# Batched 64 x 64 inner products: high and low part side by side on TensorE's stationary side, quarters summed on the other engines

**Trace summary.** How to read it: one execution, slowest core, us unless ns; L and a number is a source line. 1 busy time by engine, 2 the same in 40 slices (tenths; PEclk the granted TensorE clock), 3 DMA queues, 4 the chain that set the end, 5 groups by cost and what they waited for, 6 DMA issues and landing times.

```text
span 612.5 us, 9091 instructions
## 1 busy us (share of the span) xinstructions
PE 595.4 (97%) x3082; PEld 507.3 (83%) x3082; DVE 456.5 (75%) x1025; ACT 246.6 (40%) x421; POOL 118.6 (19%) x116
## 2 busy tenths in 40 slices
PE   9999999999999999999999999999999999999963
PEld 7888888888888888888888888888888888888852
DVE  4834777777787787778777777778777877878685
ACT  4633344443343434343344434434344434335232
POOL 1303021030403112040313103040311204030011
PEclk9999999999999999999999999999999999999986
DMA  9994103619091552809073371809055280203011
GB/s 291 176 155 56 14 1 125 82 68 137 0 194 11 157 48 74 132 25 181 0 178 28 132 74 68 137 0 199 7 162 44 87 119 36 101 0 139 1 69 69
DMA packets 152241, 54.73 MB, mean 89 GB/s; under 512 B 133796, under 2 KB 133796, under 8 KB 152228
## 3 DMA queue, kind: packets, MB, share of 16 engines
q1 hardware_dynamic: 152064, 54.54, 44.4%
q10 hardware_dynamic: 164, 0.03, 0.0%
HBM read 37.78 MB, written 16.78 MB: 89 GB/s over the span
## 4 chain that ended last, share of the span: by engine, by line
PE 95%; DVE 4%; ACT 0%; issue 0%; POOL 0%; DVEq 0%
PE ring L874 63%; PE p_bank L781 15%; PE o_bank L781 7%; PE ring L803 3%; PE pt_bank L899 2%; PE rk_bank L781 2%; PE rk_bank L912 1%; DVE stats L678 1%; DVE x_res L673 1%; PE p_bank L809 1%; PE pt_bank L781 0%; DVE s_sb L586 0%; ACT x_res L426 0%; DVE u_lo L490 0%; DVE mean_var L689 0%
## 5 line engine op out<-in xcount | busy, mean ns | idle before, releaser
L326 POOL TENSOR_TENSOR xt_lo<-xt_raw,xt_hi 128x512 fp32r<-128x512 f32 x64 | 82.1, 1295 | 323.5 <-ACT xt_hi L393 323.4
L874 PE MATMUL ring<-xt_hi,tri_lo 128*128 128x512 f32 x320 | 124.6, 389 | 0.0
L874 PE MATMUL ring<-xt_hi,tri_hi 128*128 128x512 f32 x320 | 124.5, 389 | 0.0
L874 PE MATMUL ring<-xt_lo,tri_hi 128*128 128x512 f32 x320 | 124.5, 389 | 0.0
L357 ACT CAST y_hi<-ring 128x512 fp32r<-128x512 f32 x128 | 75.2, 588 | 108.2 <-PE ring L874 105.1
L490 DVE TENSOR_TENSOR y_lo<-ring,y_hi 128x512 fp32r<-128x512 f32 x128 | 88.5, 692 | 33.1 <-ACT y_hi L357 27.4
L874 PE MATMUL ring<-wvo_hi,xt_hi 128*128 128x512 f32 x256 | 102.9, 402 | 0.0
L874 PE MATMUL ring<-wvo_hi,xt_lo 128*128 128x512 f32 x256 | 100.4, 392 | 0.0
L874 PE MATMUL ring<-wvo_lo,xt_hi 128*128 128x512 f32 x256 | 99.9, 390 | 0.0
L781 PE MATMUL p_bank<-y_hi,xt_hi 128*128 128x256 f32 x256 | 73.7, 288 | 0.0
L781 PE MATMUL p_bank<-y_hi,xt_lo 128*128 128x256 f32 x256 | 72.3, 282 | 0.0
(11 more groups left out here) (158 smaller groups left out, 856.7 us busy)
## 6 DMA issues: line engine op xcount, KB each, us to landing
x_in<-in_x_dram SPq DMA_DIRECT2D x64, 256.0 KB, 6.7
x_res<-in_x_dram SPq DMA_DIRECT2D x16, 1024.0 KB, 5.4
out_dram<-x_res SPq DMA_DIRECT2D x64, 256.0 KB, 2.0
x_res<-in_L_gnn_W_lang_dram SPq DMA_DIRECT2D x4, 256.0 KB, 3.8
w_o_raw<-in_L_gnn_W_O_dram SPq DMA_DIRECT2D x4, 256.0 KB, 5.4
x_res<-in_L_gnn_W_grav_dram SPq DMA_DIRECT2D x4, 256.0 KB, 6.0
x_in<-in_L_gnn_W_V_dram SPq DMA_DIRECT2D x4, 256.0 KB, 6.9
mask<-in_adj_dram ACTq DMA_DIRECT2D x2, 16.0 KB, 5.6
```

The lines of the kernel that those rows point to most:

```text
L326: nc.gpsimd.tensor_tensor(xt_lo[parity][:, c, :], xt_raw[:, c, :], xt_hi[parity][:, c, :], ALU.subtract).then_inc(xt_lo_done, 1)
L874: done = nc.tensor.matmul(dst[:], lhs_t, rhs, start=m == 0, stop=m == len(terms) - 1)
```

**Old kernel.**

| what | value |
|---|---|
| median of three runs | 614.3 us |
| lowest, highest | 614.12, 614.67 us |
| profiled execution, its span | 614.37 us, 612.5 us |
| busy: PE, DVE, ACT, POOL | 595.4, 456.5, 246.6, 118.6 us |
| granted TensorE clock, mean of the span | 0.988 of full speed |
| PE's waits for DVE's `k_sb` (tail), `kt_lo`, `s_sb` | 5.3, 1.4, 1.1 us, each once |

**Task.**

```python
z_l, z_g, v = (einsum('bnd,ed->bne', x, W) for W in (W_lang, W_grav, W_V))
zn  = z_l / max(norm(z_l), EPS)
A_l = max(zn @ zn^T, 0) * not_eye                      # per batch, 64 x 64
d2  = max(sq + sq^T - 2 * z_g @ z_g^T, 0)
A_g = exp(-d2 / (2 * sigma^2)) * not_eye
K   = w_l * row_norm(A_l * adj) + (1 - w_l) * row_norm(A_g * adj)
out = layernorm(x + (K @ v) @ W_O^T)
```

**Modification.**

`P` of one 128-token tile was 12 matmuls of 256 columns (4 chunks of features, three products each), with the stationary side holding 128 tokens, two batches. Now the stationary side of a matmul holds the high and the low part of one batch (64 + 64 columns, `xt_pair`), and the moving side the high and the low part of `y` for both weights (2 x 2 x 64 columns). That is 8 matmuls of 256 columns for a tile, and it yields four quarters, high by high to low by low, which are to be summed: DVE adds the two halves of the bank (`add_p`), ACT moves the quarters that lie on the other 64 partitions (`move_p`), POOL adds them (`mix`), and DVE adds what is left after the transpose. ACT also fills the high halves of `xt_pair` (`pair_up`).

`P` has two PSUM banks instead of one; the transposes of `P` and of `K` and the rows of norms share one bank. `bn_stats` gives way to a row sum that comes with the residual's addition and to sums of squares on ACT. The normalization of a group is done one body later, there is one `x_in` buffer instead of two, and the order is new on every engine. The last body and the tail have no order of their own for `u` any more: all fills of `u` come before the tail.

```diff
-        p_sb = sb("p_sb", [P, PAIRS, 2, 2, P])
+        p_sb = sb("p_sb", [P, PAIRS, 2, 2, 2, N])
+        p_far = sb("p_far", [P, PAIRS, 2, 2, N])
+        p_mix = sb("p_mix", [P, PAIRS, 2, 2, N])
...
# GpSimd
+                def mix(pair):
+                    if main:
+                        pool.wait_ge(p_far_ready, PAIRS * i + pair + 1)
+                        for h in range(2):
+                            rows = slice(h * N, (h + 1) * N)
+                            nc.gpsimd.tensor_tensor(p_mix[rows, pair], p_sb[rows, pair, :, :, h, :], p_far[rows, pair],
+                                                    ALU.add).then_inc(mix_ready, 1)
...
# ScalarE
+                def pair_up(c):
+                        blocks = xt_pair[parity][:, c].rearrange("p t (q n) -> p t q n", n=N)[:, :, 0:4:3, :]
+                        nc.scalar.copy(blocks, xt_hi[parity][:, c, :].rearrange("p (t q n) -> p t q n", t=T, q=2)
+                                       ).then_inc(xt_pair_done, 1)
+                def move_p(pair):
+                        act.wait_ge(p_saved, PAIRS * i + pair + 1)
+                        for h in range(2):
+                            rows, far = slice(h * N, (h + 1) * N), slice((1 - h) * N, (2 - h) * N)
+                            done = nc.scalar.copy(p_far[rows, pair], p_sb[far, pair, :, :, h, :])
+                        done.then_inc(p_far_ready, 1)
+                def squares(t):
+                        nc.scalar.activation(centred[:], x_res[1 - parity][:, t, :], ACT.Square, bias=neg_mean[:, t:t + 1],
+                                             accum_out=sum_sq[:, t:t + 1]).then_inc(sum_sq_ready, 1)
...
# VectorE
+                def add_p(pair):
+                        dve.wait_ge(p_copied, PAIRS * i + pair + 1)
+                        flat_p = p_sb[:, pair].rearrange("p a k h m -> p a (k h m)")
+                        nc.vector.tensor_add(flat_p, p_halves()[1], flat_p).then_inc(p_saved, 1)
...
-                        nc.vector.tensor_add(r, o_bank_of(t, tail)[:], r).then_inc(o_added, 1)
-                        nc.vector.bn_stats(stats[:, t, :], x_res[1 - parity][:, t, :]).then_inc(stats_ready, 1)
+                        nc.vector.scalar_tensor_tensor(r, o_bank_of(t, not main)[:], 1.0, r, ALU.mult, ALU.add,
+                                                       accum_out=row_sum[:, t:t + 1]).then_inc(o_added, 1)
...
# TensorE
-                        for c in range(C):
-                            terms += three(hi[:, c, tok], lo[:, c, tok], y_hi[:, c, :, tok], y_lo[:, c, :, tok])
-                        done = product(p_bank[:, 2 * a * P:2 * (a + 1) * P].rearrange("p (k m) -> p k m", k=2), terms)
+                        if t == 2:
+                            pe.wait_ge(p_saved, PAIRS * i + 1)
+                        for h in range(2):
+                            dst = p_bank[a].rearrange("p (s k h m) -> p s k h m", s=2, k=2, h=2)[:, :, :, h, :]
+                            tok = slice(t * P + h * N, t * P + (h + 1) * N)
+                            done = product(dst, [(both[:, c, t, h * P:(h + 1) * P], y_both[:, c, :, :, tok])
+                                                 for c in range(C)])
...
-                if tail:
-                    fill("u", 3)
-                if tail:
-                    transpose_k()
-                fill("u", 0, halfway=transpose_k)
+                fill("u", 0)
                 inner_products(0)
+                inner_products(1)
+                transpose_k()
+                fill("u", 1)
                 attend(0)
-                inner_products(1)
+                inner_products(2)
+                if main:
+                    transpose_p(0)
                 attend(1)
+                inner_products(3)
+                fill("u", 2, halfway=lambda: attend(2))
+                transpose_p(1)
+                fill("u", 3, halfway=lambda: attend(3))
+                if not main:
                     attend(2)
                     attend(3)
```

More of the change, by code:

```diff
@@ L120, in graph_attention_kernel @@
         wvo_lo = sb("wvo_lo", [P, C, D], F32R)
-        x_in = [sb(f"x_in{i}", [P, C, GT]) for i in range(2)]
+        x_in = sb("x_in", [P, C, GT])
         xt_raw = sb("xt_raw", [P, C, GT])
@@ L126, in graph_attention_kernel @@
         xt_hi = [sb(f"xt_hi{i}", [P, C, GT], F32R) for i in range(2)]
-        xt_lo = [sb(f"xt_lo{i}", [P, C, GT], F32R) for i in range(2)]
-        y_hi = sb("y_hi", [P, C, 2, GT], F32R)
-        y_lo = sb("y_lo", [P, C, 2, GT], F32R)
+        xt_pair = [sb(f"xt_pair{i}", [P, C, T, 2 * P], F32R) for i in range(2)]
+        xt_lo = [pair[:, :, :, N:N + P] for pair in xt_pair]
+        y_both = sb("y_both", [P, C, 2, 2, GT], F32R)
+        y_hi, y_lo = y_both[:, :, 0], y_both[:, :, 1]
         u_hi = [sb(f"u_hi{i}", [P, T, D], F32R) for i in range(2)]
         u_lo = [sb(f"u_lo{i}", [P, T, D], F32R) for i in range(2)]
-        raw = {"lang": x_res[0], "grav": x_res[1], "v": x_in[1], "o": sb("w_o_raw", [P, C, D])}
+        raw = {"lang": x_res[0], "grav": x_res[1], "v": xt_raw, "o": x_in}
         split = {
@@ L169, in graph_attention_kernel @@
         ring = [bank(f"ring{i}") for i in range(RING)]
-        p_bank = bank("p_bank")
-        pt_bank = bank("pt_bank")
-        rk_bank = bank("rk_bank")
+        p_banks = ctx.enter_context(nc.psum_tensor("p_banks", [P, 2 * D], F32))
+        p_bank = [p_banks[:, a * D:(a + 1) * D] for a in range(2)]
+        turn_bank = bank("turn_bank")
         o_bank = bank("o_bank")
-        head = ring + [p_bank, pt_bank, rk_bank, o_bank]
+        head = ring + p_bank + [turn_bank, o_bank]
         w_loaded = {k: [sem(f"w_{k}_loaded{c}") for c in range(C)] for k in ("lang", "grav", "v", "o")}
@@ L186, in graph_attention_kernel @@
         gates_ready = sem("gates_ready")
-        x_in_loaded = [sem(f"x_in_loaded{i}") for i in range(2)]
+        x_in_loaded = sem("x_in_loaded")
         xt_turned, xt_hi_done, xt_lo_done = sem("xt_turned"), sem("xt_hi_done"), sem("xt_lo_done")
+        xt_pair_done = sem("xt_pair_done")
         x_res_loaded = [sem(f"x_res_loaded{i}") for i in range(2)]
@@ L221, in o_bank_of, with p_halves, squares_of @@
         def o_bank_of(t, tail):
-            return (o_bank, p_bank, pt_bank, o_bank)[t] if tail else o_bank
+            return (o_bank, p_bank[0], p_bank[1], ring[0])[t] if tail else o_bank
+        def p_halves():
+            both = p_banks[:].rearrange("p (a s f) -> p s a f", a=2, s=2)
+            return both[:, 0], both[:, 1]
         def loads_of(g, parity):
             return DMA // 2 * (g - parity) + DMA
-        def squares_of(g, parity):
-            return QUADS * loads_of(g, parity)
+        def squares_of(g):
+            return QUADS * DMA * (g + 1)
         def each_iteration(eng, body):
[L236 to L239, removed]
+            body(0, 0, finish=False, close=False)
+            body(1, 1, close=False)
+            with eng.Fori(2, G - 3, 2) as i:
+                body(i, 0)
+                body(i + 1, 1)
+            body(G - 2, 0)
             body(G - 1, 1, last=True)
-            body(G, 0, tail=True)
+            body(G, 0, main=False)
         block = ctx.enter_context(nc.Block())
@@ L260, in _ @@
[L260 to L267, removed]
-                if i + 2 < G:
[L269 to L281, removed]
@@ L283, in _, with load_residual, store @@
-            for i in range(G + 1):
-                body(i, i % 2, first=i == 0, last=i == G - 1, tail=i == G)
+                    sp.dma_start(x_in[q * SQ:(q + 1) * SQ].rearrange("s c (j r) -> s c j r", r=SQ),
+                                 x_sq[g, q]).then_inc(x_in_loaded, DMA)
+            def load_residual(g):
+                sp.dma_start(x_res[g % 2][:], x_t[g]).then_inc(x_res_loaded[g % 2], DMA)
+            def store(g):
+                for t in range(T):
+                    sp.wait_ge(normed, T * g + t + 1)
+                    sp.dma_start(out_t[g, :, t, :], x_res[g % 2][:, t, :]).then_inc(stored, DMA)
@@ new lines, in _ @@
+            sp.wait_ge(ring_ready, W_O_AT + C)
+            load_squares(0)
+            for g, name in ((0, "lang"), (1, "grav")):
+                sp.wait_ge(w_hi[name], C)
+                sp.wait_ge(w_lo[name], C)
+                load_residual(g)
+            sp.wait_ge(xt_turned, C)
+            load_squares(1)
+            for i in range(G):
+                if i > 1:
+                    store(i - 2)
+                    sp.wait_ge(stored, DMA * T * (i - 1))
+                    load_residual(i)
+                if i + 2 < G:
+                    sp.wait_ge(xt_turned, C * (i + 2))
+                    load_squares(i + 2)
@@ L286, in _ @@
+            store(G - 2)
+            store(G - 1)
+            sp.wait_ge(stored, DMA * T * G)
         @block.gpsimd
@@ L320, in inverse_norms, with transposed_lo @@
                                         ALU.pow).then_inc(inv_norm_ready, 1)
-            def transposed_lo(g, parity):
```

(225 more changed lines are left out.)

131 lines of the change are left out of this document (42 added, 89 removed).

**After the run.** The edit saved 3.2% of the run time.

The changed kernel takes 594.43 us (median of four runs, 594.14 to 594.57); the kernel before took 614.21 us beside it. The ratio is 0.9678, with a 95% interval of 0.9664 to 0.9693: 3.2% faster. The profiled execution has a span of 592.6 us, 19.9 us less than before.

A forecast was written before the change was run, and what follows sets the result against it. The prediction took TensorE to bound the kernel, with 95% of the chain its own work. It summed 614.3 - 30.7 (fewer matmuls) + 3 (waits in groups) + 7 (tail) = 593.6 us, and forecast 593.5 us, range 587 to 605 us.

The forecast's parts named there:

- Runs of 64 columns stream like runs of 128: Inner-product matmuls on TensorE: eight of 256 columns take 0.96 us a tile instead of 1.44 us for twelve.
- the saving of 30.7 us: TensorE's inner products: 0.48 us saved per tile, over 64 tiles.
- The other engines keep up; 0.2 us a group, 3 us in all: VectorE and ScalarE stay under a group's time; TensorE's wait in each group adds 0.2 us, 3 us in all.
- The wait named: Second K u matmul waits for a residual addition that stands behind more work: 0.2 us per group.
- The prediction's time of a group, 32.5 us: Roughly what a group would take after the change; VectorE and ScalarE were to stay under it.
- The tail gets longer by 7 us: After the last group: TensorE's wait has no u left to fill it, and normalizations precede the exponential; 7 us added.
- The two reasons given: In the tail: nothing of u left for TensorE's wait; four normalizations of 0.81 us ahead of the exponential on ScalarE.
- The strongest way to slower: P's longer hand-over or ScalarE's fuller order stalls TensorE over 1.5 us every group: about 618 us; slower had chance 0.06.

**Why the prediction was right, and where its sizes were off.**

**Main cause.** The kernel is 19.8 us faster because a tile of inner products is 8 matmuls of 256 columns instead of 12, on the engine that sets the time. In the chain a tile fell from 1.44 to 0.955 us; 64 tiles make 31 us. Two runs show it from either side. The old kernel with nothing changed but 8 matmuls (one of the three products left out) took 589.95 us, 24 us less. The new kernel with 12 matmuls again took 621.96 us, 27.5 us more.

**"Runs of 64 columns stream like runs of 128."** Right: a matmul stepped by 0.119 us in either layout, and the saving of 30.7 us was forecast to within 0.3 us.

**"The other engines keep up; 0.2 us a group, 3 us in all."** This is the term that was mis-sized. The wait named was there, at the size named: the second `K u` matmul trio took 0.89 instead of 0.70 us. Its reason, more work ahead of the residual's addition, is not needed for it: the old kernel with 8 matmuls for a tile lost 0.45 us a group to waits for this addition, without that work. But TensorE's waits inside groups cost 7.3 us in all, not 3 us. With both of them taken out by order the kernel took 586.97 us, its span was 585.3 against 592.6 us, and a group's period fell from 33.37 to 33.01 us. The second one was overlooked: the prediction counted the work of VectorE and ScalarE but not that of GpSimd. GpSimd makes the low part of the next group's x and now also adds the quarters (0.73 us each, four in a group), and the first fill of `y` waits for it: 1.3 us in the first group, and 0.2 us in most later ones. In the first group two of these additions, 0.68 and 0.75 us, stand in the chain right ahead of the subtractions that TensorE waits for. That they are what delays it is read from these rows; no run moved them. The prediction's time of a group, 32.5 us, was low as well: 34.93 - 1.92 is 33.0 us. Nothing hung on it.

**"The tail gets longer by 7 us."** Nearly so for the tail, but too high for the kernel. From the last fill of `u` to the end took 26.7 us against 20.8 us, 5.9 us more. The two reasons given were there: no fill of `u` is left to run in TensorE's wait, and the normalizations stand ahead of the exponential. In the old kernel with its special order of the last group undone this stretch took 24.8 us, 4.0 us more. In the changed kernel with the exponential ahead of the normalizations TensorE's wait in the tail was 1.7 us shorter, and the kernel took 592.37 us, 2.1 us less. The 0.2 us that remain were not taken apart.

**What was not in the sum.** The special order had a price of its own ahead of the tail: a wait of 1.1 us for the transposes of `P`, and slower transposes and trios around it. With the order undone in the old kernel this stretch took 31.5 instead of 33.5 us, so that the kernel as a whole took only 1.9 us more. These 2.0 us are on the good side, and the tail cost 5.9 - 2.0 = 3.9 us instead of 7 us. (That run also did the normalization of the group before the last ahead of the tail, so its numbers are those of both together.)

So 614.2 - 30.9 + 7.3 + 5.9 - 2.0 = 594.5 us, beside 594.43 us measured. The terms are not known as closely as this agrees: the first norms along rows came at 72.2 us, and at 71.8 us in the run in which only the tail's order was changed. That the forecast of 593.5 us came this close is luck in part: the waits were taken too low by 4.3 us, and this was set off by a tail taken too high by 3.1 us.

**The strongest way to slower** was a hand-over that stalls TensorE by over 1.5 us in every group. It was there as a mechanism, at 0.36 us.

**What to carry to other kernels.**

Where one engine carries 95% of the chain, count what leaves its stream by the step from one instruction to the next, and then walk every other engine's order once, the idle ones too: a chore given to a lightly loaded engine (29% busy here) can delay what that engine already delivered. A wait for all parts of an operand at the start of a fill can be split to the parts as they are used, which cost nothing here and was part of 7 us. And an order that was fitted to the tail has a price when a rewrite drops it, but measure it: here it was 2 us.

**What the runs showed of the hardware.**

A short wait of TensorE can cost more than it shows. The timeline of the changed kernel, at the start of a group's `y`:

```profile
296.39 1.05 DVE L664 TENSOR_TENSOR att<-s_sb,eye 128x512 f32<-128x512 f32 x1
...
296.84 1.75 POOL L337 TENSOR_TENSOR xt_pair<-xt_raw,xt_hi 128x512 fp32r<-128x512 f32 x1
...
298.39 0.40 PE L910 MATMUL ring<-wvo_hi,xt_pair 128*128 128x512 f32 x1
...
298.65 0.19 PEld L910 LDWEIGHTS ring<-xt_hi,tri_hi 128*128 128x128 f32 x1 [0.29 <-POOL xt_pair L337]
298.65 0.50 PE L910 MATMUL ring<-xt_hi,tri_hi 128*128 128x512 f32 x1
...
298.98 0.40 PE L910 MATMUL ring<-xt_pair,tri_hi 128*128 128x512 f32 x1
```

The matmul came 0.26 us after the one before it instead of 0.23 us, which is nearly nothing. But its weight load had also been held back and starts at the same moment, and the next matmul follows only 0.33 us later. So the wait costs 0.03 us in front of the matmul and 0.10 us behind it. The Trainium skill, "TensorE: Matmul & The Clock Gate", section "Step-by-step: what each phase is for", says that weight loads can be pulled ahead of matmuls in flight. This trace agrees: in steady stretches a load of 0.19 us is hidden beside every matmul, even where matmuls step by 0.12 us.

The same lines show two engines that take longer where they run at the same time. VectorE's product with the identity takes 1.05 us beside GpSimd's subtraction, and 0.69 us in the tail after that subtraction is done for good; the subtraction takes 1.75 us here and 1.28 us at its shortest. The Trainium skill, "GPSIMD Engine Reference", section "8. Key points", says that GpSimd shares its SBUF interfaces with VectorE and meets contention where a VectorE instruction has two inputs in SBUF. The trace agrees in this place, by those numbers. Without the 0.47 us that it added, the subtraction would have ended before TensorE needed it; that is argued from the rows, as no run took the two apart.
